# Layer 1's first heads: two rank matmuls moved, six unread matmuls taken out, a conversion a slot sooner

## The edit

The two rank matmuls, which stood on TensorE ahead of the slots, now follow the transposes of step (2, 6). The unread matmuls at (5, 7), (6, 3) and (6, 5), two each, are gone. `wou_lo` (the low part of the output weights) is computed at step (6, 4) instead of (7, 6). The clearing of `acc` covers 256 columns instead of 512.

```diff
--- before.py
+++ after.py
@@ -1025,7 +1025,8 @@
 SPREAD_AT = ((5, 0), (5, 2))
 GATHER_AT = tuple((5, u) for u in range(3, 7))
 TURN_AT = (5, 7)
-KEEP_AT = {(5, 0): 2, (5, 1): 2, (5, 2): 2, (5, 3): 5, (5, 7): 2, (6, 2): 2, (6, 3): 2, (6, 5): 2}
+KEEP_AT = {(5, 0): 2, (5, 1): 2, (5, 2): 2, (5, 3): 5, (6, 2): 2}
+RANKS_AT = (2, 6)
 HIDDEN_AT = ((6, 0), (6, 1), (6, 3), (6, 4))
 RESULT_AT = ((6, 6), (6, 7))
 STACK_AT = (8, 9, 10, 11)
@@ -1376,7 +1377,7 @@
 
             def mod(c, u):
 
-                if (c, u) == (LAG_X + 2, 6):
+                if (c, u) == (LAG_X + 1, 4):
                     dve.wait_ge(s_["wou_hi"], 1)
                     dve.scalar_tensor_tensor(wou_lo[:, :, :], wou_f, YS, wou_hi[:, :, :], ALU.mult, ALU.subtract
                                              ).then_inc(s_["wou_lo"], 1)
@@ -1391,7 +1392,7 @@
                     dve.wait_ge(s_["mod_pe"], MOD["blk"])
                     dve.tensor_tensor(blk[:, :], acc[:, 0:D], bt2[:, :], ALU.add).then_inc(s_["mod_dve"], 1)
                     dve.wait_ge(s_["mod_dve"], MOD["blk32"])
-                    dve.memset(acc[:, :], 0.0).then_inc(s_["set_acc"], 1)
+                    dve.memset(acc[:, 0:D], 0.0).then_inc(s_["set_acc"], 1)
                 if (c, u) == (LAG_X + 3, 2):
                     dve.tensor_scalar(blk_hi, blk[:, :], YS, None, ALU.mult).then_inc(s_["mod_dve"], 1)
                 if (c, u) == (LAG_X + 3, 5):
@@ -1557,11 +1558,13 @@
             pe.transpose(acc[:, 0:B], thr_r, idf[0:B, 0:B]).then_inc(s_["mod_pe"], 1)
             keep_running(5)
 
-            ranks = acc[:, 0:B * NI].rearrange("p (b i) -> p b i", b=B)
-            pe.wait_ge(s_["mod_dve"], MOD["sum3"])
-            pe.matmul(ranks, bef[:, :], sel, start=True, stop=False)
-            pe.matmul(ranks, ones[:, :], sums[:, 1, :, NI - 1:2 * NI - 1], start=False, stop=True
-                      ).then_inc(s_["mod_pe"], 1)
+            def ranks():
+
+                places = acc[:, 0:B * NI].rearrange("p (b i) -> p b i", b=B)
+                pe.wait_ge(s_["mod_dve"], MOD["sum3"])
+                pe.matmul(places, bef[:, :], sel, start=True, stop=False)
+                pe.matmul(places, ones[:, :], sums[:, 1, :, NI - 1:2 * NI - 1], start=False, stop=True
+                          ).then_inc(s_["mod_pe"], 1)
 
             def keep_running_beside(c, u):
 
@@ -1712,6 +1715,8 @@
                         ins.then_inc(s_["pe_sc"], 1)
                         if c < LAG_X:
                             keep_running(2)
+                        if (c, u) == RANKS_AT:
+                            ranks()
                     t = c - LAG_M
                     if u == 4 and item(t):
```

## The program it belongs to

```python
scores = jnp.einsum('bhqd,bhkd->bhqk', Q, K) / jnp.sqrt(jnp.float32(Dh))
probs = jax.nn.softmax(scores, axis=-1)
ctx = jnp.einsum('bhqk,bhkd->bhqd', probs, V)
...
weights = jnp.einsum('bsd,do->bso', x, W_r).squeeze(-1) + b_r
topk_vals, topk_idx = jax.lax.top_k(weights, K)
threshold = topk_vals[:, -1]
sel_mask = weights > threshold[:, None]
xg = jnp.take_along_axis(x, topk_idx[..., None], axis=1)
h = jax.nn.gelu(jnp.einsum('bkd,df->bkf', xg, W1) + b1)
blk = jnp.einsum('bkf,fd->bkd', h, W2) + b2
```

## Where the time went without the edit

| | us |
|---|---|
| median of three runs | 1051.08 (1050.72 to 1051.76) |
| profiled execution, own time | 1053.45 |
| its span | 1051.4 |
| PE busy over the span | 1001.6 (95%) |
| DVE busy over the span | 890.0 (85%) |
| layer 1's block starts (first instructions) | 660.3 |
| PE busy in 674 to 697 us | 23.00 of 23.00 |
| PE busy in 698 to 700 us | 1.04 of 2.00 |
| granted clock, 701 to 703 us (1.00 in 705 to 730 us) | 0.50 |
| PE busy in 710 to 720 us | 9.69 of 10.00 |
| clearing of `acc`, 512 columns, DVE L1394 | 0.48, starting at 697.02 |
| `wou_lo`, DVE L1381 | 0.68, starting at 706.87 |
| row maximum, DVE L1411 | 1.22 each, x256 |

### Its profile

One profiled execution on the slowest core, in us unless ns is written; L12 is line 12 of the kernel. 1 busy time (PEld: TensorE's weight loads), 2 busy tenths in 40 slices (PEclk: granted clock), 3 DMA queues, 4 the chain that ended last, 5 costly groups with the idle time before them and its releaser, 6 DMA issues. The chain is left out here.

```text
span 1051.4 us, 27425 instructions
## 1 busy us (share of the span) xinstructions
PE 1001.6 (95%) x8878; PEld 644.5 (61%) x8878; DVE 890.0 (85%) x1926; ACT 799.6 (76%) x2123; POOL 706.0 (67%) x984
## 2 busy tenths in 40 slices
PE   4899999999999999999999998899999999999997
PEld 2578888878878878888788876443333333333333
DVE  7988888888888888988988896779989898888882
ACT  4766777777777777777777774359999999998995
POOL 6898879889889888888887883415555554443231
PEclk8999999999999999999999999999999999999999
DMA  8111001011011010101000000500000000000001
GB/s 283 45 51 32 18 22 32 13 32 25 17 28 24 19 26 23 25 21 24 24 14 19 24 11 22 177 1 7 2 18 17 2 2 2 13 11 12 12 2 41
DMA packets 46528, 31.35 MB, mean 30 GB/s; under 512 B 27636, under 2 KB 44212, under 8 KB 46132
## 3 DMA queue, kind: packets, MB, share of 16 engines
q1 hardware_dynamic: 45732, 29.37, 9.5%
q10 hardware_dynamic: 656, 0.24, 0.1%
HBM read 18.36 MB, written 4.19 MB: 21 GB/s over the span
## 5 line engine op out<-in xcount | busy, mean ns | idle before, releaser
L1411 DVE TENSOR_REDUCE l_mxv<-l_mx 128x1 f32<-128x1024 f32 x256 | 300.8, 1219 | 39.9 <-PE l_mx L1679 36.5
L1288 ACT ACTIVATE l_prob<-l_sc 128x512 f32<-128x512 f32 x512 | 272.2, 610 | 15.2 <-PE l_sc L1691 13.2
L763 POOL TENSOR_TENSOR rm<-ss,half_neg 128x5 f32<-128x5 f32 x128 | 158.7, 1240 | 8.1 <-DVE ss L671 8.1
L772 POOL TENSOR_TENSOR t<-t 128x320 f32<-128x320 f32 x128 | 111.6, 872 | 76.9 <-DVE t L638 76.3
L1679 PE MATMUL l_mx<-l_kt,l_qt 48*128 48x512 f16 x512 | 154.6, 382 | 8.4 <-DVE l_mxv L1411 7.6
L1691 PE MATMUL l_sc<-l_qt,l_kt 50*128 50x512 f16 (+1 forms) x512 | 161.4, 383 | 0.1
L1660 PE MATMUL l_acc<-l_prob,qkv_all 128*17 128x256 f32 x2048 | 154.9, 386 | 0.0
L930 PEld LDWEIGHTS pv<-v,probs 128*128 128x128 f32 x1024 | 130.6, 191 | 9.7 <-issue 5.0
L930 PE MATMUL pv<-v,probs 128*128 128x65 f32 x1024 | 130.0, 270 | 0.2 <-ACT probs L519 0.2
L405 ACT ACTIVATE nat<-t 128x256 f16<-128x256 f32 (+1 forms) x256 | 79.3, 361 | 63.3 <-POOL t L790 62.2
L519 ACT ACTIVATE probs<-sc,neg_bound 128x512 f32<-128x512 f32 x128 | 87.9, 687 | 24.8 <-PE sc L960 21.5
(11 more groups left out here) (236 smaller groups left out, 2498.1 us busy)
## 6 DMA issues: line engine op xcount, KB each, us to landing
v<-v SPq DMA_DIRECT2D x240, 16.2 KB, 1.8
qkv_all<-w_qkv SPq DMA_DIRECT2D x3, 768.0 KB, 9.2
xn_all<-xs SPq DMA_DIRECT2D x16, 128.5 KB, 2.0
xa<-x SPq DMA_DIRECT2D x16, 128.0 KB, 2.5
qkv_all<-w_o SPq DMA_DIRECT2D x4, 512.0 KB, 4.8
xc<-x SPq DMA_DIRECT2D x16, 128.0 KB, 2.3
out<-xc SPq DMA_DIRECT2D x16, 128.0 KB, 1.9
l_wt<-w SPq DMA_DIRECT2D x2, 1024.0 KB, 5.9
```

Source lines behind the costliest of these rows:

```text
L763: return pool.tensor_tensor(dst, src, half_neg[:, 0:k], ALU.pow)
L772: pool.tensor_tensor(t1[:, b, :, :], t1[:, b, :, :], t2[:, :, :], ALU.add).then_inc(s_["pool_u"], 1)
L1288: act.activation(prob[:, (y * NI + u) % NPR, h * 512:(h + 1) * 512], sc[:, k % NSC, :], ACT.Exp, scale=D1 ** -0.5).then_inc(s_["act_sc"], 1)
L1411: dve.tensor_reduce(mxv[:, x % 2, u:u + 1], mx[:, MX[k] % 2, :], AX.X, ALU.max).then_inc(s_["dve_mx"], 1)
```

## Expected

TensorE's own program was taken as the bound in slots 5 and 6, moving the pipeline of 32 heads behind; 1.0 + 1.25 + 0.4 = 2.65 us gave 1048.4 us, with the clock open; predicted 1048.3 us, range 1046.3 to 1050.0.

## On the chip

Change in run time: -0.29%.

The changed kernel takes 1049.87 us (median of 20 runs, 1048.30 to 1053.57); the kernel before took 1052.88 us in the same measurement (20 runs). The ratio is 0.9971, 95% interval 0.9962 to 0.9980: 3.0 us faster, with 2.1 to 4.0 us in the interval. A second, independent measurement (experiment 6) gave 0.9977, 0.9967 to 0.9987, or 2.4 us.

A forecast was written before the change was run, and what follows sets the result against it.

The forecast's parts named there:

- Ranks behind the transposes: Front of layer 1's block: TensorE's 1.01 us wait before the rank matmuls filled with needed work; hotw caps gain; 1.0 us.
- Three unread pairs: TensorE, slots 5 and 6: each removed pair frees 0.44 to 0.54 us of issue, ScalarE's results being ready; 1.25 us.
- VectorE: Slots 7 and 8: half the clearing saves 0.2 us, moving wou_lo should remove a 0.31 us wait; 0.4 us counted.
- The clock, an open term: After idle time at 698 to 700 us: 0.50 clock costs some 1.6 us; shorter gap may avoid it, chance 0.25.
- The way to the other side: Slots 5 to 7: without unread matmuls the clock falls, stays down 10 us, 5 us lost, about 1053.4; slower 0.04.

The follow-up runs named there:

- experiment 6: The changed kernel run again, only an empty line added at its end, against the kernel before: 1050.37 us against 1052.67, ratio 0.9977.

## Looking back

### Why the prediction was right

The forecast was 1048.3 us, 2.8 us faster, and faster by over 0.2% as the likeliest outcome. Measured were 1049.87 against 1052.88 us, 3.0 us faster, and in a second measurement 2.4 us. The main cause is TensorE's program in layer 1's first slots, which bounds the stage: it no longer stands idle ahead of the rank matmuls (worth 1.0 us) and issues six unread matmuls less (1.1 us). Between the opening of the block and slot 8 it now reaches each step up to 2.3 us sooner (step (c, u) is step u of slot c; the transposes of step (8, 0) start at 44.27 and 44.28 us into the block in two traces, against 46.57 in the trace of before in which the clock did not fall there). Most of what is gained there reaches the end, since the pipeline of 32 heads behind keeps its pace: in the first trace of each kernel the lead stays within 0.02 us from slot 9 to slot 24 and from there to the last slot. In between, at one wait of TensorE in slot 24, it loses 0.51 us, and 0.34 between the second traces, so that 1.95 of 2.30 us are left there. That wait is longest in the three traces of kernels without the unread pairs (0.32 to 0.82 us over the shortest of all; five traces of kernels with them have 0.30 us once and else nothing), but it also moves by 0.3 to 0.5 us between traces of the same code; whether the change lengthens it stays open.

- **Ranks behind the transposes, forecast 1.0 us: held.** The forecast was that the 1.01 us wait is filled with work and that the weighted one-hot table, which ends on GpSimd at 668.6 us, caps the gain at 1.0. With the ranks moved and nothing else, step (5, 0) came 1.25 us sooner, the spread transposes that need the table 1.03, and step (7, 0) 0.98.
- **Three unread pairs, forecast 1.25 us: right in kind, too large.** With them alone taken out, steps (5, 7) to (7, 0) took 14.63 us instead of 15.71, so 1.08. The issue time of 0.44 to 0.54 us a pair was not all free. Behind the second pair the float32 weights of the hidden layer had been loaded during the pair (0.21 us ahead of their matmul) and now start with it, and that stretch is 0.10 us longer. The forecast had ScalarE's results ready by the end of the matmuls ahead of each pair or within 0.1 us; for the third pair this was misread, for the GELU ended 0.70 us after them (691.37 against 690.67 us). The pair had hidden part of that wait, and in the changed kernel the GELU ends only 0.15 us before the matmuls that read it start.
- **VectorE, forecast 0.4 us: 0.24 us.** The shorter clearing of `acc` (0.27 instead of 0.48 us) did what was said: the wait behind it fell from 0.43 to 0.17 us. The forecast also had the wait in slot 8 go with wou_lo's 0.68 us; it went only from 0.31 to 0.22 us, and a wait of 0.22 us for a maximum stands in later slots of both kernels too. With both VectorE edits alone the stretch from step (7, 0) to the transposes of (8, 0) took 10.68 us instead of 10.92; in the changed kernel the lead over before, counted from step (7, 0), is 0.34 us at the shortened wait in slot 8 and 0.25 again three steps on, so wou_lo's move gained nothing that lasts.
- **The clock, an open term with a reason that didn't hold.** The forecast took the fall of the granted clock in slot 7, from 1.00 to 0.50, as a consequence of the idle 0.96 us at 698 to 700 us, to be avoided with chance 0.25 if the gaps shrank. The unchanged kernel, run again with the same waits of 0.44 and 0.52 us, kept its full clock, and was 1.51 us earlier for it. The kernel without the pairs kept it over the same waits as well, the one with the ranks alone did not. Three of five traces with the long waits had the fall in slot 7, none of three with the short ones; that is too few to say that the short ones protect. Over the timed runs of the second measurement the mean granted clock was 0.9952 (12 runs) for the changed kernel and 0.9956 (23 runs) for before, with standard errors of 0.0005 and 0.0003: no gain from the clock is shown. In the first measurement it was 0.9957 for the changed kernel (20 runs); for before none is on record there.
- **The way to the other side** (the clock falls and stays down where the unread matmuls are gone) was not seen in any of three traces without them.

The sum by steps is 0.98 + 1.08 + 0.24 = 2.30 us, and the two kernels differ by 46.57 - 44.27 = 2.30 in slot 8. The forecast of 2.65 was 0.35 too high. The measured 3.0 us (2.1 to 4.0) and 2.4 us (1.4 to 3.5) both hold 2.3; the 1.95 us left in the last slot lie in the second interval and just below the first. So that the time came out as near as 2.8 against 3.0 us is partly luck: the schedule gave less than forecast, and scatter made up for it. The median of 1049.87 us lies only 0.13 us below the upper end of the forecast range of 1046.3 to 1050.0. That it came out 1.6 us above the forecast has no cause in the change: the kernel before stood at 1052.88 us beside it, not at the 1051.08 of its first three runs.

The single edits, timed, give more than their steps: 2.2 us (1.2 to 3.3) for the ranks alone, 2.0 (0.6 to 3.3) for the pairs, 1.3 (0.1 to 2.4) for VectorE's two edits, 5.5 together. The clock accounts for part of it: its mean was 0.9963, 0.9957 and 0.9953 in them and only 0.9947 in the runs of before beside them. Brought to equal mean clock (an estimate, by 0.67 us of span for each 0.001) they are 1.1, 1.4 and 0.7 us, each with a standard error of about 0.2, and the whole change in its second measurement is 2.4. Whether the ranks' place has a part in the higher clock isn't shown. With the gap ahead of the ranks filled by four more unread matmuls instead, the ratio was 1.0002 (0.9993 to 1.0010) and the mean clock 0.9955, that of before.

### What to carry to other kernels

On an engine that bounds its stage, a wait in front of work that nobody needs yet can be won up to the next true dependence: find work behind it that is ready, and look where the next engine's result caps the gain. Here a wait of 1.01 us gave 1.25 us at the next slots and 1.03 once the table on GpSimd was waited for. Taking out an unread matmul gives back less than its issue time where the next weight load or another engine's result had been hidden under it (here 1.08 us for three pairs, listed with 1.43), so count its removal by the start of the step behind. Before a single trace's clock fall is made a term of a sum, take a second trace of the same kernel: here the fall was missing in it, a difference of 1.5 us.

### What the runs showed of the hardware

- The places of the clock's falls differ between executions of one kernel. In eight traces the granted clock fell in the first 40 us each time, and else at about 630 us (two traces), at the entry of layer 1 from 661 to 668 us (two), in slot 7 (three) and in the last microseconds (two); one trace of the changed kernel had a single long fall, from 21 to 29 us, and none after it.
- In the 52 timed runs of before that list a clock, spans went with it by 0.67 us for each 0.001 of mean clock: 1048.7 us at 0.998 (6 runs), 1050.8 at 0.995 (14), 1052.9 at 0.992 (5). Most of the scatter of about 5 us is this.
- A shorter wait need not be a gain. In slot 7 a wait of 0.52 us put down to ScalarE became one of 0.31 put down to VectorE when VectorE's clearing ahead of it was halved, yet from the start of the step before to the start of this one it took 1.12 us in one kernel and 1.13 in the other: a matmul of the step before had started 0.20 us later.
